# Attention on Trainium2: who copies the row maxima under the queries, and how far ahead they are made

**Profiler page.** The page is one execution under the profiler, slowest core; times in us unless marked ns, Lnnn a source line. Parts: engine busy times, 40 slices in busy tenths (PEclk is TensorE's granted clock), DMA queues, the critical chain, the costliest instruction groups (busy, mean ns, idle before and its releaser), DMA issues.

```text
span 118.4 us, 2201 instructions; the slowest of 8 cores (115.8 to 118.4 us)
## 1 busy us (share of the span) xinstructions
PE 105.4 (89%) x785; PEld 70.0 (59%) x785; DVE 69.0 (58%) x174; ACT 70.9 (60%) x157; POOL 44.1 (37%) x82
## 2 busy tenths in 40 slices
PE   6899089999379897999999999889899999999990
PEld 2477034275269794656776984455676654567880
DVE  0295888740785967579727213849969635643111
ACT  4565827644996712868965964079999834633210
POOL 8964867749798696000000000546650000000000
PEclk9999955557985999999999999999999999999999
DMA  2889999999999993000244510000000000000001
GB/s 62 178 248 336 285 284 329 325 318 304 302 336 326 318 325 138 1 0 0 65 112 133 177 50 0 3 0 6 0 0 6 0 6 0 3 0 0 0 0 44
DMA packets 5546, 14.85 MB, mean 125 GB/s; under 512 B 720, under 2 KB 2384, under 8 KB 5464
## 3 DMA queue, kind: packets, MB, share of 16 engines
q1 hardware_dynamic: 5536, 14.72, 40.0%
HBM read 14.20 MB, written 0.52 MB: 124 GB/s over the span
## 4 chain that ended last, share of the span: by engine, by line
PE 66%; DVE 12%; ACT 11%; DMA 3%; issue 3%; POOL 2%; DVEq 0%
PE bank L1188 21%; PE bank L1210 10%; PE bank L1077 5%; PE bank L1141 4%; PE bank L1025 3%; ACT bank L571 3%; DMA firsts<-in_first 3%; PE bank L1294 3%; PE bank L1082 3%; PE bank L1199 3%; PE bank L1092 2%; PE bank L1255 2%; DVE early L738 2%; POOL room L459 2%; PE bank L1284 2%
## 5 line engine op out<-in xcount | busy, mean ns | idle before, releaser
L1188 PE MATMUL bank<-w_gu,xnt 128*128 128x384 f32 (+4 forms) x80 | 25.4, 462 | 0.0
L1188 PEld LDWEIGHTS bank<-w_gu,xnt 128*128 128x128 f32 x80 | 14.6, 189 | 8.3 <-issue 1.2
L935 DVE SCALAR_TENSOR_TENSOR experts_room<-experts_room,weight,bank 128x176 f32<-128x176 f32 (+9 forms) x25 | 7.7, 357 | 12.9 <-ACT experts_room L631 12.9
L1025 PE MATMUL bank<-warm 128*128 128x512 bf16 x43 | 13.4, 429 | 1.2 <-DVE mean_of L727 1.2
L1210 PE MATMUL bank<-w_down,experts_room 128*128 128x256 f32 (+1 forms) x56 | 13.6, 381 | 0.0
L631 ACT ACTIVATE experts_room<-bank,rstd_m 128x384 f32<-128x384 f32 (+2 forms) x10 | 5.5, 555 | 10.5 <-PE bank L1188 10.5
L1141 PE MATMUL bank<-ident_f,room 128*128 128x128 f32 x64 | 10.0, 312 | 1.8 <-POOL room L459 1.7
L967 DVE TENSOR_REDUCE mx<-bank 128x2 f32<-128x512 f32 x16 | 9.9, 684 | 2.7 <-PE bank L1255 2.5
L339 POOL TENSOR_TENSOR room<-room,q_tables 128x128 f32<-128x128 f32 x2 | 0.8, 428 | 28.5 <-ACT room L668 28.5
L1210 PEld LDWEIGHTS bank<-w_down,experts_room 128*128 128x128 f32 (+1 forms) x56 | 9.9, 190 | 1.3 <-issue 0.3
L1141 PEld LDWEIGHTS bank<-ident_f,room 128*128 128x128 f32 x64 | 9.1, 222 | 2.6 <-POOL room L459 2.6
(11 more groups left out here) (209 smaller groups left out, 186.6 us busy)
## 6 DMA issues: line engine op xcount, KB each, us to landing
w_gu<-in_gu SPq DMA_DIRECT2D x6, 768.0 KB, 15.1
w_down<-in_down SPq DMA_DIRECT2D x8, 384.0 KB, 15.1
k_stack<-scratch SPq DMA_DIRECT2D x9, 128.0 KB
w_gu<-in_gu SPq DMA_DIRECT2D x1, 777.0 KB, 8.8
w_gu<-in_gu SPq DMA_DIRECT2D x1, 776.0 KB, 15.3
kvs<-in_kv SPq DMA_DIRECT2D x1, 514.0 KB, 6.8
w_down<-in_down SPq DMA_DIRECT2D x2, 256.0 KB, 19.3
w_gu<-in_gu SPq DMA_DIRECT2D x1, 512.0 KB, 15.7
```

Of the source, the lines that this page charges most:

```text
L1025: pe.matmul(spare[:, 0:FILL], warm[:, 0:P], warm[:, 0:FILL], start=True, stop=True)
L1188: last = pe.matmul(banks[c % 2][:, 0:cols.stop - cols.start], xnt[:, e, :], w[:, e, cols], start=(e == 0), stop=(e == 1))
```

**Starting point.**

| what | value |
|---|---|
| device time, 3 executions | 120.89 us median, 120.09 to 120.97 |
| the profiled execution's own time | 120.24 us |
| its span, slowest core (the 8 cores: 115.8 to 118.4 us) | 118.4 us |
| PE busy | 105.4 us (89%) |
| ACT busy | 70.9 us (60%) |
| DVE busy | 69.0 us (58%) |
| POOL busy | 44.1 us (37%) |
| L967, reductions on DVE | x16, 9.9 us, 684 ns each |
| L703, exponentials on ACT | x16, 8.8 us, 598 ns each |
| L1284, second scores on PE | x64, 6.0 us, 219 ns each |

**Task.**

```python
q = apply_axial_rope(q, pos_map)
k = apply_axial_rope(k, ctx_pos_map)
scale = 1.0 / np.sqrt(HEAD_DIM).astype(np.float32)
logits = jnp.einsum('bqhd,bkhd->bhqk', q, k) * scale
w = jax.nn.softmax(logits, axis=-1)
attn = jnp.einsum('bhqk,bkhd->bqhd', w, v)
attn = attn.reshape(b, n, N_HEADS * HEAD_DIM)
return attn @ Wout + bout
```

**Change tried.** All eight groups' rows are now copied by VectorE, each in two instructions: the 32 by 128 block goes from PSUM into a small bfloat16 tile `m_rows`, and from there into the rows of four heads. The copies of groups 0 to 5 are placed between the reductions, each after the reduction of pair 2j + 5. The three lags become 5, 7 and 10. ScalarE has no copies of maxima left. The semaphore `m_by_dve` is gone; `m_copied` counts all copies. The hunk with the semaphores' names is left out here.

```diff
@@ -227,6 +227,7 @@
         q_tables = sb("q_tables", [P, 2, FREQS])
         mx = sb("mx", [P, NH])
         m_rest = sb("m_rest", [P, NH])
+        m_rows = sb("m_rows", [P, 2, T], BF16)
         m_wide = sb("m_wide", [P, MAX_GROUPS, P], BF16)
         m_parts = m_wide[:, :, STACK:]
         recip = sb("recip", [P, NH])
...
@@ -285,8 +286,8 @@
         XNT_BANKS, Y_MOE = (bank[1], bank[4]), bank[2]
         G_BANKS, U_BANKS, T_BANKS = (bank[3], bank[4]), (bank[5], bank[6]), (bank[7], bank[1])
         Q_BANKS, QT_BANKS = (bank[7], bank[0]), (bank[4], bank[5], bank[6], bank[3])
-        S1_BANKS, S2_BANKS, MT_BANK, O_BANKS = bank[0:3], (bank[4], bank[5], bank[6]), bank[7], (bank[3], bank[3], bank[7], bank[1])
-        MT_BANKS_DVE, OT_BANKS, AT_BANKS, Z_BANK = (bank[7], bank[1], bank[2]), (bank[5], bank[6]), (bank[0], bank[4]), bank[3]
+        S1_BANKS, S2_BANKS, O_BANKS = bank[0:3], (bank[4], bank[5], bank[6]), (bank[3], bank[3], bank[7], bank[1])
+        MT_BANKS, OT_BANKS, AT_BANKS, Z_BANK = (bank[7],) * 6 + (bank[1], bank[2]), (bank[5], bank[6]), (bank[0], bank[4]), bank[3]
         K_BANK, V_BANK, Q_MEAN_BANK = bank[6], bank[2], bank[0]
 
         MOE = {"m0": dict(chunks=CHUNKS0, nr=E + 1, gate=2, features=F0),
...
@@ -316,8 +317,7 @@
                     if a < end and b > start]
 
 
-        LAG_MAX, LAG_EXP, LAG_VALUES = 6, 8, 11
-        ROWS_BY_ACT = MAX_GROUPS - len(MT_BANKS_DVE)
+        LAG_MAX, LAG_EXP, LAG_VALUES = 5, 7, 10
         EXP_RING = 8
         QUERIES_AT = {0: 3, 2: 4, 3: 5, 4: 6, 6: 7}
         HALF_TURN = PAIRS - 3
...
@@ -673,13 +673,6 @@
                 ch.then(act.activation(q_stack[0:STACK, 4 * i:4 * i + 4, :],
                                        QT_BANKS[i % 4][0:STACK, :].rearrange("p (h l) -> p h l", h=4), ACT.Copy), q_copied)
 
-            def maxima_rows(j):
-
-                act.wait_ge(m_turned_ready, j + 1)
-                ch.then(act.activation(q_stack[STACK:, group_heads(j), :],
-                                       MT_BANK[STACK:, 0:T].unsqueeze(1).broadcast_to([BLOCK, 2 * GROUP_PAIRS, T]),
-                                       ACT.Copy), m_copied)
-
             def region_rows(start, end):
                 act.wait_ge(pv_done, 2 * end)
                 ch.then(act.activation(o_rows[:, start:end, :],
...
@@ -690,13 +683,9 @@
                 act.wait_ge(attn_turned, half + 1)
                 ch.then(act.activation(attn_t[:, half, :], AT_BANKS[half][:, 0:T], ACT.Copy), attn_copied)
 
-            for i in range(7):
+            for i in range(8):
                 queries(i)
-            maxima_rows(0)
-            queries(7)
             for m in range(PAIRS):
-                if m % GROUP_PAIRS == 0 and m // GROUP_PAIRS + 1 < ROWS_BY_ACT:
-                    maxima_rows(m // GROUP_PAIRS + 1)
                 act.wait_ge(s2_ready, m + 1)
                 if m >= EXP_RING:
                     act.wait_ge(pv_done, (m - EXP_RING) // 2 + 1)
...
@@ -962,18 +951,20 @@
                             q_parts_ready)
 
             dve.wait_ge(m_zero, 1)
+            def maxima_rows(j):
+
+                dve.wait_ge(m_turned_ready, j + 1)
+                ch.then(dve.tensor_copy(m_rows[STACK:, j % 2, :], MT_BANKS[j][STACK:, 0:T]))
+                ch.behind()
+                ch.then(dve.tensor_copy(q_stack[STACK:, group_heads(j), :],
+                                        m_rows[STACK:, j % 2, :].unsqueeze(1).broadcast_to([BLOCK, 2 * GROUP_PAIRS, T])), m_copied)
+
             for m in range(PAIRS):
                 dve.wait_ge(s1_ready, m + 1)
                 ch.then(dve.tensor_reduce(mx[:, 2 * m:2 * m + 2], S1_BANKS[m % 3][:, :].rearrange("p (h k) -> p h k", h=2),
                                           AX.X, ALU.max), max_done)
-            def maxima_rows(j):
-
-                dve.wait_ge(m_turned_ready, j + 1)
-                ch.then(dve.tensor_copy(q_stack[STACK:, group_heads(j), :],
-                                        MT_BANKS_DVE[j - ROWS_BY_ACT][STACK:, 0:T].unsqueeze(1).broadcast_to(
-                                            [BLOCK, 2 * GROUP_PAIRS, T])), m_by_dve)
-
-            maxima_rows(ROWS_BY_ACT)
+                if m >= LAG_MAX and (m - LAG_MAX) % GROUP_PAIRS == 0:
+                    maxima_rows((m - LAG_MAX) // GROUP_PAIRS)
 
             j = MAX_GROUPS - 1
             of, rest = mx[:, 2 * GROUP_PAIRS * j:], m_rest[:, 2 * GROUP_PAIRS * j:]
...
@@ -986,7 +977,7 @@
             ch.then(dve.tensor_copy(middle, rest))
             ch.behind()
             ch.then(dve.tensor_tensor(fine, rest, middle, ALU.subtract), m_parts_last)
-            for j in range(ROWS_BY_ACT + 1, MAX_GROUPS):
+            for j in range(MAX_GROUPS - 2, MAX_GROUPS):
                 maxima_rows(j)
 
             dve.wait_ge(bias_ready, 1)
...
@@ -1261,17 +1252,13 @@
                     pe.wait_ge(m_parts_last, 1)
                 else:
                     pe.wait_ge(m_parts_ready, j + 1)
-                if 0 < j <= ROWS_BY_ACT:
+                if 0 < j < MAX_GROUPS - 2:
                     pe.wait_ge(m_copied, j)
-                to = MT_BANK if j < ROWS_BY_ACT else MT_BANKS_DVE[j - ROWS_BY_ACT]
-                pe.matmul(to[:, 0:T], m_wide[:, j, :], ident_b, start=True, stop=True).then_inc(m_turned_ready, 1)
+                pe.matmul(MT_BANKS[j][:, 0:T], m_wide[:, j, :], ident_b, start=True, stop=True).then_inc(m_turned_ready, 1)
 
             def scores_less_max(m):
                 j = m // GROUP_PAIRS
-                if j < ROWS_BY_ACT:
-                    pe.wait_ge(m_copied, j + 1)
-                else:
-                    pe.wait_ge(m_by_dve, j - ROWS_BY_ACT + 1)
+                pe.wait_ge(m_copied, j + 1)
                 if m < 3:
                     pe.wait_ge(q_copied, m + 5)
                 if m == 0:
```

More of the change, by code:

```diff
@@ L271, in program @@
         (q_ready, q_zero, q_tables_ready, q_second_copied, q_parts_ready, q_parts_by_pool, q_turned, q_copied, s1_ready, max_done, m_zero, m_parts_ready, m_parts_last, m_turned_ready,
-         m_copied, m_by_dve, k_sel, s2_ready, exp_done, pv_done, o_copied, o_turned, attn_ready, attn_turned, attn_copied, o_ready,
+         m_copied, k_sel, s2_ready, exp_done, pv_done, o_copied, o_turned, attn_ready, attn_turned, attn_copied, o_ready,
          stored) = (
             sem(n) for n in ("q_ready", "q_zero", "q_tables_ready", "q_second_copied", "q_parts_ready", "q_parts_by_pool", "q_turned", "q_copied", "s1_ready", "max_done",
-                             "m_zero", "m_parts_ready", "m_parts_last", "m_turned_ready", "m_copied", "m_by_dve", "k_sel", "s2_ready", "exp_done", "pv_done",
+                             "m_zero", "m_parts_ready", "m_parts_last", "m_turned_ready", "m_copied", "k_sel", "s2_ready", "exp_done", "pv_done",
                              "o_copied", "o_turned", "attn_ready", "attn_turned", "attn_copied", "o_ready", "stored"))
```

**Estimate beforehand.** VectorE's reductions were taken to bound the kernel up to group 6's rows: 78.59 plus 9.95, 0.8 and 4.0 to 4.9 gives 93.4 to 94.3 against 91.74, 1.7 to 2.6 us later. Predicted 122.9 us, range 121.2 to 124.6.

**After the run.** Run time went up by 3.0%.

The changed kernel took 124.31 us (median of 4 executions, 123.83 to 124.51), beside 120.52 us for the kernel before on the same chip (120.09 to 120.97). The ratio is 1.0297, with a 95% interval of 1.0235 to 1.0358: slower by about 3.8 us.

A forecast was written before the change was run, and what follows sets the result against it.

The forecast's parts named there:

- the main mechanism: In the attention, VectorE's string of reductions sets the pace; copies put on it make group 6's rows 1.7 to 2.6 us later.
- the price of a pair of copies: On VectorE, each group's two new copies were estimated at 0.57 to 0.70 us with overlap; seven pairs add 4.0 to 4.9.
- the sum: VectorE's time to group 6's rows: 78.59, 16 reductions (9.95), split 0.8, seven pairs 4.0 to 4.9; ready at 93.4 to 94.3.
- VectorE sets the pace, and ScalarE's gain lies off the path: In the attention, VectorE's reductions, 0.62 us each, set the pace; the 2.9 us taken off ScalarE save no time.
- The copies take 0.30 us, and 0.30 to 0.43 us: Durations on VectorE: first copy from PSUM, 128 elements, 0.30 us; second, bfloat16 from SBUF, 0.30 to 0.43 us.
- With overlap to the next instruction a pair costs 0.57 to 0.70 us: On VectorE, each pair of copies, overlapping the next instruction, adds 0.57 to 0.70 us to the string.
- The work behind the last rows is unchanged: Behind group 6's rows, TensorE's work keeps its order and runs to the end with hardly a pause.
- The shorter lags only let TensorE wait sooner: In the attention, lags 5, 7 and 10 only make TensorE wait sooner; no time was added for them.
- The other side: the two engines' strings were coupled before, and a pair costs only 0.3 us: ScalarE's copies held up TensorE's turns; group 6 ready at 91.5, kernel 120.6 or 120 us; 6% faster by over 1%.

**Why the prediction was right, and what it missed.**

It forecast 122.9 us (121.2 to 124.6) and a slower kernel; 124.31 us was measured, against 120.52 before. The direction and the main mechanism held. Two things were missed: the price of a pair of copies was too low, and the fall of TensorE's clock was not in the sum. The sum had the rows of group 6 (the seventh of eight) ready 1.7 to 2.6 us later, and they came 2.94 us later. Even its upper end gives only 123.5 us (120.89, the median known then, plus 2.6); that 124.31 lies inside the range is owed to the margin above the sum and not to a term of it, and so in part to luck.

The main cause: all eight copies of maxima lie on VectorE, which already set the pace with its 16 reductions. Five pairs of copies stand between the reductions, and each lengthens the string by 0.81 us, 4.05 us together. VectorE had been idle for 0.8 us among its reductions, in two places (0.43 and 0.35 us), and the overlap lost there comes to some 0.1 us; that slack was used up, which leaves 3.1 of the 4.05 us. From the first reduction to the end of the last one it took 10.86 us before and 13.95 us after, 3.09 us more, in agreement. Behind the last reduction the three pairs take 0.16 us less than the three single copies before (2.72 us to the last rows, 2.88 before). Hence the stretch from the first reduction to the last rows went from 13.74 to 16.67 us, 2.93 us more on every core whose TensorE clock held. With the copies alone, at the old lags, the kernel took 124.71 us against 120.11 for the kernel before on that chip; with the shorter lags alone 120.86 us. With ten matmuls whose result is not used put into TensorE's pauses, so that its clock held on all cores, it took 122.96 us. The rest of the 3.8 us is that clock, as told below.

Point by point:

- *VectorE sets the pace, and ScalarE's gain lies off the path.* Right. ScalarE lost five copies of 0.59 us and stood idle for 7.1 us ahead of its exponentials, against 0.7 us before.
- *The copies take 0.30 us, and 0.30 to 0.43 us.* Right as durations: 0.30 and 0.31 us were measured.
- *With overlap to the next instruction a pair costs 0.57 to 0.70 us.* This is the term that was mis-sized; a pair cost 0.81 us. There is no overlap to use. A reduction begins about 0.06 us before the one ahead of it has ended; a copy to partition 96 behind a reduction at partition 0, and the reduction behind the copy, begin only after that end. The two reductions and the gaps around a pair make 2.05 us with 0.61 us of copies. With the first copy taken from partition 0 it began 0.08 us before the reduction's end, and the period fell to 1.91 us (0.10 us by the earlier begin, 0.04 us by shorter copies). For five pairs the miss is 0.6 to 1.2 us (0.11 to 0.24 us each); the two pairs behind the last reduction and ahead of group 6's rows came to 0.65 and 0.62 us, inside the range. The seven pairs of the sum thus cost 5.3 us in place of 4.0 to 4.9. With 5.3 the sum has group 6's rows 2.9 to 3.0 us later, as measured. The page "VectorE: DVE Perf Modes" of the Trainium skill, section "Two Vector instructions with no wait between them", states this rule for a change of the starting quadrant, a group of 32 partitions: "A held instruction starts only when every earlier Vector instruction has finished." The traces agree: the copy that changed the starting partition began 0.02 us behind the reduction's end, the one that did not began 0.08 us before it.
- *The work behind the last rows is unchanged.* Right: 26.1 us on the same core before and after.
- *The shorter lags only let TensorE wait sooner.* The price of waiting was left out. Alone, the lags cost 0.75 us (120.86 less 120.11), and beside the copies 0.12 us of the stretch. What made TensorE wait longer is the loaded VectorE: TensorE's turns of the maxima waited 1.05 and 0.88 us for the rows of the group ahead, and behind such pauses the granted clock fell from 1.00 to 0.50 (2.4 to 1.2 GHz) on 5 of 8 cores. With the copies on VectorE and the old lags it fell on 7 of 8, with the shorter lags alone on none. The cores where it fell took 17.97 to 18.28 us for the stretch in place of 16.67, and of two cores that began the reductions together the one with the fallen clock ended 1.5 us later (122.1 and 120.6 us). With the pauses filled by the ten unused matmuls the clock held on 8 of 8 cores and the ratio to the kernel before was 1.0255, against 1.0345 and 1.0297 in the two comparisons of the changed kernel. So the clock cost roughly 0.5 to 1.1 us of the 3.8 by these ratios, whose intervals overlap in the one case and are just apart in the other. The changed kernel and a filled one that also had the cheaper first copy, run side by side, give 1.1 to 1.4 us (2.0 us between their medians, 2.3 us by their ratios, less 0.9 us of stretch). The share is not known better than that; that it lay on the path is shown more firmly by the stretches. The page "TensorE: Matmul & The Clock Gate" of the Trainium skill, section "What's actually happening", says that "the default state is throttled, and activity releases the throttle"; the traces agree in that the clock held on all eight cores once TensorE's pauses were filled.
- *The other side: the two engines' strings were coupled before, and a pair costs only 0.3 us.* The coupling was there: before, a turn on TensorE waited 0.55 us for one of ScalarE's copies, and the 0.8 us of pauses among the reductions are gone after. But the two copies alone last 0.61 us, so the gain was outweighed.

**What to carry to other kernels.**

Before work is moved from one engine to another, find which of the two sets the pace, and price each moved instruction on that engine by how much it lengthens the period (the time from one round of its work to the next), not by its own duration: here 0.61 us of copies became 0.81 us of string. An engine that is freed gains nothing if it then waits for the one that was loaded. And look at what TensorE does while it waits: a new pause can cost more than its length, through the clock behind it.

**What the runs showed of the hardware that was not expected.**

- The clock fell behind pauses of about 1 us, but only on some cores. In the profiled execution of the changed kernel all eight cores ran the same program, with the same two pauses first (1.00 to 1.06 us and 0.88 us), yet three kept the clock at 1.00 and five fell to 0.50. Over the four kernels with the copies on VectorE and no filling, it fell on 22 of 32 cores; with filling on 0 of 16. On one core of the changed kernel TensorE had been busy 2.5 us of 4 ahead of the fall; with filling it was busy 3.6 us of 4. But with one copy in place of the pair a core kept 1.00 while busy 2.2 us of 4, so what decides between the cores is not shown.
- On VectorE a copy behind a reduction began 0.08 us before the reduction's end when it started at partition 0, and 0.02 us behind it when it started at partition 96, although it did four times the partitions in the first case. Of two copies of 32 partitions in a row, both from partition 96, the second began 0.07 us before the end of the first.
- A copy of 512 bfloat16 elements for each partition within SBUF took 0.29 to 0.31 us, against 0.70 us for the same rows from float32 in PSUM.
